# A mixture-of-experts layer after cross attention: one semaphore for an expert's gate and up weights, another for its down weights

## The chip, the cores and the metric

One Trainium2 chip, one core. The metric is the device time of one execution in microseconds (us), the median of several runs.

## The reference

The input x is 8 sequences of 256 tokens with 512 features. The block adds two gated branches to it. The first is cross attention of the normalised x (32 query heads, 8 key/value heads of 16) to a context. The second is a mixture of 32 experts, on the normalised sum; each of the 2048 tokens uses its 8 best experts. Cut to the core:

```python
x = x + tanh(g_xattn[0]) * xattn(layernorm(x), ctx_512, ctx_512)
x = x + tanh(g_ffn[0]) * ffn(layernorm(x), router_w, w_gate, w_up, w_down)

# ffn: B, S, H, E, K, I = (2, 256, 512, 32, 8, 192)
probs = softmax(x @ router_w.T)
rw, sel = top_k(probs, K)
rw = rw / sum(rw, axis=-1, keepdims=True)
def body(acc, operand):
    e, wg, wu, wd = operand
    w_e = sum(where(sel == e, rw, 0), axis=-1)
    h = silu(x @ wg) * (x @ wu)
    return acc + h @ wd * w_e[:, None], None
```

## The kernel before

The kernel runs in two halves. The attention half goes over the 8 sequences, and works out the router's choice and the place of every (token, expert) pair on the way; GpSimd scatters each token's number to its place (`scatter`, L509 to L521) and reads the finished list back (L561). The expert half then works through tiles of 128 rows that belong to one expert, at least 3 tiles for each expert and 144 in this run's loops. For every tile GpSimd gathers the rows from DRAM (`gather`, L572, six tiles ahead of their use), TensorE transposes them (`transpose_x`, L842), multiplies them by the expert's gate and up weights (`gate_up`, L856, L860, L865), transposes the hidden rows (L848) and multiplies by the down weights (`down`, L881, L885), and GpSimd adds the result to its tokens' rows in DRAM (`add_rows`, L575; the first add of an expert waits until the adds before it have landed).

Weights and activations are split into a high part in the fp32r type and a low part with what is left, so an expert's weights are used as four tiles: `gu_hi`, `gu_lo` (in the memory of `qT`, so the trace shows the name qT) and `dn_hi`, `dn_lo` (in the memory of `kT`). ScalarE makes the high parts: `split_gu_hi` (L1009) in the last tile of the expert before the last, `split_dn_hi` (L1013) in the first tile of the expert before. VectorE makes the low parts: `split_gu_lo` in two halves (L1399), the second of which raises `gu_split`, and `split_dn_lo` (L1405), which raises `dn_split`. The second half of L1399 and L1405 both stand in the first tile of the expert before. In that tile VectorE does, in order: hT_hi and hT_lo (L1429, L1431), L1399, xT_lo (L1412), two small copies (L1413, L1414), h (L1420), L1405. TensorE's `down` needs hT_hi and hT_lo, and its `transpose_h` needs h.

The raw weights lie in two slots each of `w_gu` and `w_dn`. SyncE (SP) loads them in `load_expert` (L410 to L418): three DMAs of 384 KB (gate, up and down), a wait for all three on `w_in`, and then it raises `w_ready`, on which `split_gu_hi` waits. Experts 0 and 1 are loaded at once. The load of each later expert waits until both splits of the expert two before it are done:

```python
with sp.Fori(1, E // 2) as n:
    for slot in range(2):
        sp.wait_ge(gu_split, n * 2 + (slot - 1))
        sp.wait_ge(dn_split, n * 2 + (slot - 1))
        load_expert(n * 2 + slot, slot)
```

The order in which every engine works is written out by hand; there is no scheduler.

Of the kernel before, what the change touches and what calls it, by code (L numbers as in the profile page):

```python
# [22 lines left out]
def flamingo_block(nc, x, ctx, g_xattn, g_ffn, router_w, w_gate, w_up, w_down, out):  # L23
    B, S, D = x.shape
    E, _, I = w_gate.shape
    DH = D // HEADS
    G = HEADS // KV_HEADS
# [8 lines left out]
    IH = I // 2  # L36
# [18 lines left out]
    with ExitStack() as stack:  # L55
# [6 lines left out]
        def sem(name):  # L62
            return stack.enter_context(nc.semaphore(name))
# [151 lines left out]
        places_back = sem("places_back"); chosen_ready = sem("chosen_ready")  # L215
        turned_ps = sem("turned_ps"); turned = sem("turned")
        tiles_ps = sem("tiles_ps"); tiles_ready = sem("tiles_ready")
        w_in = sem("w_in"); w_ready = sem("w_ready")
        gu_hi_ready = sem("gu_hi_ready"); dn_hi_ready = sem("dn_hi_ready")
        gu_split = sem("gu_split"); dn_split = sem("dn_split")  # L220
        xhi_ready = sem("xhi_ready"); hthi_ready = sem("hthi_ready"); y_open = sem("y_open")
# [8 lines left out]
        def wait(eng, s, value):  # L230

            if not isinstance(value, int) or value > 0:
                eng.wait_ge(s, value)
# [51 lines left out]
        def rounds(eng, body):  # L285

            body(Round(0, 0))
            with eng.Fori(0, (B - 4) // 2) as n:
                body(Round(2 * n + 1, 1, n))
                body(Round(2 * n + 2, 0, n + 1))  # L290
            for b in range(B - 3, B + 1):
                body(Round(b, b % 2))
# [27 lines left out]
        def of_slot(t, e, width, stride=None):  # L320

            return t[:, bass.ds((e & 1) * (stride or width), width)]
# [18 lines left out]
        @block.sync  # L341
        def _(sp):
            def cut(t, b, n):

                return t[bass.ds(b * S, n * S), :] if not isinstance(b, int) else t[b * S:(b + n) * S, :]

            xf = x.rearrange("b s d -> (b s) d")
            cf = ctx.rearrange("b s d -> (b s) d")

            def load_x(b, q):  # L350
                sp.dma_start(x_in[q][:, :, :], cut(xf, b, 1).rearrange(batch_rows, p=P)).then_inc(x_loaded[q], 16)
                sp.dma_start(ctx_in[q][:, :, :], cut(cf, b, 1).rearrange(batch_rows, p=P)).then_inc(x_loaded[q], 16)

            def load_res(b, q):
                sp.dma_start(x_res[q][:, :, :], cut(xf, b, 1).rearrange(batch_rows, p=P)).then_inc(res_loaded[q], 16)

            def insert_max(b, q):

                wait(sp, t_free, b)
                for half in range(2):  # L360
                    for part in range(2):
                        at = STK * half + 3 * DH + part
                        sp.dma_start(qT[q][at:at + 1, :, :].bitcast(F32),
                                     maxT[HEADS * part + half:HEADS * (part + 1):2, :].bitcast(F32)).then_inc(max_rows, 16)

            load_x(0, 0)
            sp.dma_start(router_sb[:, :], router_w).then_inc(consts_in, 16)
            sp.dma_start(gates_in[:, 0:1], g_xattn.partition_broadcast(P)).then_inc(consts_in, 16)
            sp.dma_start(gates_in[:, 1:2], g_ffn.partition_broadcast(P)).then_inc(consts_in, 16)
            load_x(1, 1)  # L370
            load_res(0, 0)

            sp.wait_ge(consts, 1)

            part = 2 * P // 4
            for n, stored in enumerate(x1_stored + rows_stored):
                sp.dma_start(rows_d[SPARE + n * part:SPARE + (n + 1) * part, :], zeros[0:part, :]).then_inc(stored, 16)

            def load_after(b, q):

                wait(sp, staged, (b - 1) * GROUPS)
                wait(sp, v_copied, b - 1)
                load_x(b, q)

            load_after(2, 0)
            insert_max(T_PRE, 0)

            def body(r):
                b, q = r.b, r.q
                if not r.first:  # L390

                    wait(sp, x1_ready, b * GROUPS)
                    sp.dma_start(cut(acc_d, b - 1, 1).rearrange(batch_rows, p=P),
                                 x1[1 - q][:, :, :]).then_inc(x1_stored[1 - q], 16)
                if not r.tail_only and not r.last:
                    load_res(b + 1, 1 - q)
                if not (isinstance(b, int) and b + 3 >= B):
                    load_after(b + 3, 1 - q)
                if not r.first:

                    wait(sp, w_rows, b)
                    sp.dma_start(cut(rows_d, b - 1, 1).rearrange(batch_rows, p=P),
                                 rows_sb[1 - q][:, :, :]).then_inc(rows_stored[1 - q], 16)
                if not r.tail_only and not r.last:
                    insert_max(r.t("M") + 1, 1 - q)

            rounds(sp, body)


            def load_expert(e, slot):  # L410
                one = (slice(e, e + 1) if isinstance(e, int) else bass.ds(e, 1))
                gu = w_gu[:, slot * GU_W:(slot + 1) * GU_W].rearrange("p (n w) -> p n w", n=2)
                for n, w in enumerate((w_gate, w_up)):
                    sp.dma_start(gu[:, n, :], w[one].rearrange("o (p c) i -> p (o c i)", p=P)).then_inc(w_in, 16)
                sp.dma_start(w_dn[:, slot * WD_W:(slot + 1) * WD_W],
                             w_down[one].rearrange("o (p c) n -> p (o c n)", p=IH)).then_inc(w_in, 16)
                sp.wait_ge(w_in, (e + 1) * 48)
                sp.sem_inc(w_ready, 1)  # L418

            load_expert(0, 0)  # L420
            load_expert(1, 1)
            with sp.Fori(1, E // 2) as n:
                for slot in range(2):

                    sp.wait_ge(gu_split, n * 2 + (slot - 1))
                    sp.wait_ge(dn_split, n * 2 + (slot - 1))
                    load_expert(n * 2 + slot, slot)


            sp.wait_ge(moe_done, 1)  # L430
            out_rows = out.rearrange("b s d -> (b s) d")
            for n in range(COPIES):
                rows = slice(n * T // COPIES, (n + 1) * T // COPIES)
                sp.dma_start(out_rows[rows, :], acc_d[rows, :]).then_inc(out_done, 16)
            sp.wait_ge(out_done, COPIES * 16)
# [478 lines left out]
        def _(act):  # L914
# [95 lines left out]
                         of_slot(w_gu, e, GU_W).rearrange("p (n c i) -> p c n i", c=DC, n=2)).then_inc(gu_hi_ready, 1)  # L1010

            def split_dn_hi(e):
                act.copy(of_slot(dn_hi, e, WD_W, SLOT), of_slot(w_dn, e, WD_W)).then_inc(dn_hi_ready, 1)  # L1013

            def rows_hi(i):
# [10 lines left out]
            def tile(i, first_splits=None, last_splits=None):  # L1026
                p, other, slot = act.snap(i & 1), act.snap((i + 1) & 1), act.snap(i & 7)
                silu(i + 1, other)
                rows_hi(i + 2)
                if first_splits is not None:  # L1030
                    split_dn_hi(first_splits)
                if last_splits is not None:
                    split_gu_hi(last_splits)

                act.wait_ge(y_open, i + 1)
                act.copy(add_idx[:, bass.ds(slot, 1)], tile_tokens[:, bass.ds(i, 1)])
                act.wait_ge(y_full, i + 1)
                act.copy(y_ring[:, bass.ds(slot * D, D)], s_exp_both[:, bass.ds(p * (2 * S), D)]).then_inc(y_free, 1)  # L1038
# [3 lines left out]
            act.activation(silu_g[:, 0:1], gates[:, 0:1], ACT.Silu)  # L1042
            split_gu_hi(0)
            split_dn_hi(0)
            split_gu_hi(1)
            act.wait_ge(turned_ps, 1)
# [430 lines left out]
```

## Time and profile before

| what | us |
|---|---|
| median of 3 runs | 1124.09 (1122.62 to 1125.69) |
| the profiled execution's own time | 1125.93 |
| its span in the trace | 1124.2 |
| attention half, first scatters | 0 to about 440 |
| last scatters, lists, first gathers | about 440 to 495 |
| expert tiles | about 495 to 1101 |
| last adds and the copy to the output | about 1101 to 1124 |

Of the span TensorE's matmuls are busy for 86%, VectorE for 65%, GpSimd for 54% and ScalarE for 49%. Stretches are given in us from the span's start. A row of a timeline gives start, duration, engine, line, operation, output<-inputs and count, and in brackets how long the engine sat idle before it and what ended that. "SPq" is SP's queue, which issues DMAs and waits.

### The profile page before, as it was taken

To read this page: it belongs to the slowest core of one execution; us is meant where nothing else is said; L and a number is where in the kernel's file an instruction comes from. 1 tells how busy PE (TensorE), PEld (TensorE's weight loads), DVE (VectorE), ACT (ScalarE), POOL (GpSimd) and SP (SyncE) were. 2 spreads that over 40 slices of the span, in tenths; PEclk is the share of its full clock that TensorE was granted. 3 is DMA by queue.
4 is the path that set the end of the run, shared out by engine and by line. 5 is a ranking of instruction groups with operands and counts; after the bars stand their busy time and mean duration, and the time that the engine had idled before them with its cause. 6 is when DMAs were issued, how large, how long until landed. Compare 5 with 4: busy or idle time off the path is not lost.

```text
span 1124.2 us, 27397 instructions
## 1 busy us (share of the span) xinstructions
PE 970.8 (86%) x6188; PEld 804.3 (72%) x6189; DVE 732.8 (65%) x1834; ACT 551.6 (49%) x1249; POOL 609.7 (54%) x569
## 2 busy tenths in 40 slices
PE   4799796988879773179999999999999999999991
PEld 4566574656657342169899989898989988999881
DVE  7777876777776625346667676676767677666651
ACT  4578574756756451024445444454444454444430
POOL 5220334435453446546667666666666666666661
PEclk9798897989888885589999999999999999999996
DMA  3202202020110103248888988898898988888676
GB/s 111 74 2 64 84 20 67 20 63 22 40 60 3 42 21 100 75 120 186 178 187 184 215 205 174 202 184 210 167 214 171 211 203 178 197 180 175 126 117 176
DMA packets 62589, 141.27 MB, mean 126 GB/s; under 512 B 12080, under 2 KB 14640, under 8 KB 62416
## 3 DMA queue, kind: packets, MB, share of 16 engines
q0 software_dynamic: 36928, 79.56, 36.6%
q1 hardware_dynamic: 25616, 61.19, 17.1%
q8 instruction: 19, 0.31, 0.1%
q14 instruction: 26, 0.21, 0.1%
HBM read 92.37 MB, written 52.00 MB: 128 GB/s over the span
## 4 chain that ended last, share of the span: by engine, by line
PE 55%; POOL 2%; issue 1%; DMA 1%; DVE 0%; ACT 0%; POOLq 0%; ACTq 0%
PE s_exp L881 12%; PE s_max L856 9%; PE s_max L865 9%; PE s_max L860 9%; PE s_exp L885 6%; PE t_ps L842 6%; PE o_ps L848 3%; POOL places L520 2%; DMA acc<-q_stage,add_idx 0%; PE tq_ps L833 0%; DMA probs<-expert_rows,tile_tokens 0%; DMA token_of<-places 0%; POOL acc L575 0%; ACT xT_hi L1019 0%; PE tk_ps L828 0%
## 5 line engine op out<-in xcount | busy, mean ns | idle before, releaser
L575 POOL DMA_INDIRECT acc<-q_stage,add_idx x144 | 238.1, 1654 | 132.2 <-DMA acc<-q_stage,add_idx 58.0
L572 POOL DMA_INDIRECT probs<-expert_rows,gather_idx x142 | 170.2, 1199 | 79.5 <-issue 46.0
L1136 DVE TENSOR_REDUCE maxima<-s_max 128x2 f32<-128x512 f32 x240 | 156.5, 687 | 47.5 <-PE s_max L671 36.8
L943 ACT ACTIVATE probs<-s_exp 128x512 f32<-128x512 f32 x256 | 144.3, 608 | 65.4 <-PE s_exp L688 64.0
L1023 ACT ACTIVATE silu_g<-s_max (+1 forms) x145 | 48.0, 331 | 252.6 <-PE s_max L865 252.6
L881 PE MATMUL s_exp<-kT,hT_hi 96*128 x576 | 169.6, 416 | 0.1
L1412 DVE TENSOR_TENSOR xT_lo<-t_ps,xT_hi 128x512 fp32r<-128x512 f32 x146 | 100.8, 690 | 104.3 <-ACT xT_hi L1019 104.3
L520 POOL DMA_INDIRECT places<-token_of_row,place x128 | 125.4, 979 | 49.6 <-issue 37.0
L865 PE MATMUL s_max<-qT,xT_lo 128*128 (+1 forms) x580 | 138.7, 361 | 0.0
L688 PE MATMUL s_exp<-qT,kT 128*128 128x512 f32 x256 | 113.1, 491 | 22.6 <-DMA qT<-maxT 15.2
L856 PE MATMUL s_max<-qT,xT_hi 128*128 (+1 forms) x580 | 128.3, 343 | 1.2 <-ACT xT_hi L1019 1.0
L860 PE MATMUL s_max<-qT,xT_hi 128*128 (+1 forms) x580 | 126.4, 339 | 0.0
L1038 ACT COPY q_stage<-s_exp x144 | 84.7, 588 | 76.0 <-PE s_exp L885 76.0
L671 PE MATMUL s_max<-kT,qT 128*128 128x256 f32 x448 | 98.9, 326 | 26.2 <-DVE maxima L1136 25.5
L483 POOL TENSOR_TENSOR q_stage<-xn,q_stage 128x256 fp32r<-128x256 f32 x32 | 23.4, 731 | 175.5 <-ACT k_stage L927 175.4
L856 PEld LDWEIGHTS s_max<-qT,xT_hi 128*128 128x128 f32 x580 | 104.6, 189 | 18.5 <-issue 7.8
L881 PEld LDWEIGHTS s_exp<-kT,hT_hi 96*128 96x128 f32 x576 | 97.7, 189 | 15.8 <-issue 1.9
L1420 DVE SCALAR_TENSOR_TENSOR h<-silu_g,w_tok,s_max (+1 forms) x145 | 83.1, 573 | 39.8 <-DVE gather_idx L1414 39.6
L860 PEld LDWEIGHTS s_max<-qT,xT_hi 128*128 128x128 f32 x580 | 104.5, 189 | 0.0
L671 PEld LDWEIGHTS s_max<-kT,qT 128*128 128x128 f32 x448 | 71.6, 207 | 39.9 <-DVE maxima L1136 27.9
L1429 DVE CAST hT_hi<-o_ps 96x256 fp32r<-96x256 f32 x144 | 59.9, 416 | 59.0 <-PE o_ps L848 58.7
L865 PEld LDWEIGHTS s_max<-qT,xT_lo 128*128 128x128 f32 x580 | 95.6, 190 | 0.0
(180 smaller groups left out, 1601.8 us busy)
## 6 DMA issues: line engine op xcount, KB each, us to landing
w_gu<-in_L_ffn_w_gate SPq DMA_DIRECT2D x32, 384.0 KB
w_gu<-in_L_ffn_w_up SPq DMA_DIRECT2D x32, 384.0 KB
w_dn<-in_L_ffn_w_down SPq DMA_DIRECT2D x32, 384.0 KB
expert_rows<-rows_sb SPq DMA_DIRECT2D x8, 544.0 KB, 2.8
x_in<-in_x SPq DMA_DIRECT2D x8, 512.0 KB, 4.9
x_res<-in_x SPq DMA_DIRECT2D x8, 512.0 KB, 4.5
acc<-x SPq DMA_DIRECT2D x8, 512.0 KB, 3.3
out<-acc SPq DMA_DIRECT2D x8, 512.0 KB, 8.1
```

The costliest lines, as they stand in the source:

```text
L520: pool.indirect_dma_start(places_d, bass.IndirectOffsetOnAxis(place[q][:, at:at + 1].bitcast(U32), 0), token_of_row[q][:, c:c + 1], None). ...
L572: pool.indirect_dma_start(xg[slot], None, rows_d, bass.IndirectOffsetOnAxis(tokens.bitcast(U32), 0)).then_inc(x_got[slot], 16)
L575: pool.indirect_dma_start(acc_d, bass.IndirectOffsetOnAxis(tokens.bitcast(U32), 0), y[slot], None, compute_op=ALU.add).then_inc(y_sent[slo ...
L671: m = pe.matmul(s_max[u % 2][:, half * S:(half + 1) * S], qT[q][:, 2 * j + i, c * P:(c + 1) * P], kT[q][:, j, half, :], start=True, stop=True)
L688: pe.matmul(s_exp[half], kT[q][:, j, half, c * P:(c + 1) * P], qT[q][:, 2 * j:2 * j + 2, :], start=True, stop=True).then_inc(sexp_full, 1)
L856: pe.matmul(gu_ps[p][:, 0:2 * I], xT_hi[:, c * P:(c + 1) * P], slot_of(gu_hi, c * 2 * I, off, 2 * I), start=(c == 0), stop=False)
L860: pe.matmul(gu_ps[p][:, 0:2 * I], xT_hi[:, c * P:(c + 1) * P], slot_of(gu_lo, c * 2 * I, off, 2 * I), start=False, stop=False)
L865: m = pe.matmul(gu_ps[p][:, 0:2 * I], xT_lo[:, c * P:(c + 1) * P], slot_of(gu_hi, c * 2 * I, off, 2 * I), start=False, stop=(c == DC - 1))
L881: pe.matmul(y_ps[p], hT_hi[:, c * P:(c + 1) * P], slot_of(w, c * D, off, D), start=(c == 0 and w is dn_hi), stop=False)
L943: act.activation(probs[j % 2][:, c, half * 2 * S:(half + 1) * 2 * S], s_exp[half], ACT.Exp, scale=SCORE_SCALE).then_inc(sexp_free, 1)
L1136: dve.tensor_reduce(maxima[:, c, 4 * j + 2 * i:4 * j + 2 * i + 2], banks[u % len(banks)][:, :].rearrange("p (a s) -> p a s", a=2), AX.X, A ...
L1412: dve.tensor_tensor(xT_lo[:, :], xT_ps[:, :], xT_hi[:, :].bitcast(F32), ALU.subtract).then_inc(xt_ready, 1)
```

## The change

`load_expert` now waits by itself. It waits for `gu_split`, issues gate and up on `w_in`, waits for `dn_split`, and issues down on a semaphore of its own, `dn_in`. Then it waits for gate and up and raises `w_ready`, and waits for down and raises a new `dn_ready`. ScalarE's `split_dn_hi` waits on `dn_ready`.

```diff
-            def load_expert(e, slot):
+            def load_expert(e, slot, freed=None):
+                if freed is not None:
+                    sp.wait_ge(gu_split, freed)
                 one = (slice(e, e + 1) if isinstance(e, int) else bass.ds(e, 1))
                 gu = w_gu[:, slot * GU_W:(slot + 1) * GU_W].rearrange("p (n w) -> p n w", n=2)
                 for n, w in enumerate((w_gate, w_up)):
                     sp.dma_start(gu[:, n, :], w[one].rearrange("o (p c) i -> p (o c i)", p=P)).then_inc(w_in, 16)
+                if freed is not None:
+                    sp.wait_ge(dn_split, freed)
                 sp.dma_start(w_dn[:, slot * WD_W:(slot + 1) * WD_W],
-                             w_down[one].rearrange("o (p c) n -> p (o c n)", p=IH)).then_inc(w_in, 16)
-                sp.wait_ge(w_in, (e + 1) * 48)
+                             w_down[one].rearrange("o (p c) n -> p (o c n)", p=IH)).then_inc(dn_in, 16)
+                sp.wait_ge(w_in, (e + 1) * 32)
                 sp.sem_inc(w_ready, 1)
+                sp.wait_ge(dn_in, (e + 1) * 16)
+                sp.sem_inc(dn_ready, 1)
...
             with sp.Fori(1, E // 2) as n:
                 for slot in range(2):
-
-                    sp.wait_ge(gu_split, n * 2 + (slot - 1))
-                    sp.wait_ge(dn_split, n * 2 + (slot - 1))
-                    load_expert(n * 2 + slot, slot)
+                    load_expert(n * 2 + slot, slot, n * 2 + (slot - 1))
...
             def split_dn_hi(e):
+                act.wait_ge(dn_ready, e + 1)
                 act.copy(of_slot(dn_hi, e, WD_W, SLOT), of_slot(w_dn, e, WD_W)).then_inc(dn_hi_ready, 1)
```

SP's loop over the experts before, one load for each slot. ISA rows are register work and waits.

```order
L414 ISA [waits dn_split,gu_split]
L414 DMA w_gu<-in_L0_ffn_w_gate 128x768
L414 DMA w_gu<-in_L0_ffn_w_up 128x768
L415 DMA w_dn<-in_L0_ffn_w_down 96x1024
L417 ISA
L414 ISA [waits w_in,dn_split,gu_split]
```

The same place with the change:

```order
L416 ISA [waits gu_split]
L416 DMA w_gu<-in_L0_ffn_w_gate 128x768
L416 DMA w_gu<-in_L0_ffn_w_up 128x768
L419 DMA w_dn<-in_L0_ffn_w_down 96x1024 [waits dn_split]
L421 ISA
L423 REGISTER_ALU [waits w_in]
L416 ISA [waits dn_in,gu_split]
```

The wait on `dn_split` has moved from ahead of the gate's DMA to ahead of down's; the next load is still behind the landing of all three.

ScalarE in the first tile of an expert before, from the high part of the rows to the high part of the down weights:

```order
L1019 CAST xT_hi<-t_ps 128x512 [waits gu_full,xt_full]
L1013 REGISTER_ALU x2
L1013 ISA
L1013 COPY kT<-w_dn 96x1024
L1036 ISA [waits y_open]
```

And with the change:

```order
L1023 CAST xT_hi<-t_ps 128x512 [waits gu_full,xt_full]
L1016 REGISTER_ALU
L1017 REGISTER_ALU [waits dn_ready]
L1017 REGISTER_ALU
L1017 ISA
L1017 COPY kT<-w_dn 96x1024
L1040 ISA [waits y_open]
```

One register instruction and one wait came in ahead of the copy; nothing else on this engine moved, and TensorE, VectorE and GpSimd have the same rows as before.

## Rows read from the trace of the kernel before

**Rows 1.** The chain of work that ended last, shares of the span by engine.
```profile
PE 55%; POOL 2%; issue 1%; DMA 1%; DVE 0%; ACT 0%; POOLq 0%; ACTq 0%
```

**Rows 2.** Windows: us, busy time of each engine (instructions), granted clock, DMA share, GB/s.
```profile
500.00:1100.00 600.00, 599.68 (x3412) 541.15 (x3410) 405.59 (x943) 276.65 (x629) 402.79 (x282) 1.00 0.84 184
```

**Rows 3.** Who waited for whom, TensorE, 495 to 1124: total us, times, longest.
```profile
PE s_max L856 <- issue: 0.2, 1, 0.2
```

**Rows 4.** Who waited for whom, whole span: ScalarE's waits for weights.
```profile
ACT qT L1009 <- SPq L418: 11.4, 2, 8.2
```

**Rows 5.** Timeline: the start, 440 to 480 us.
```profile
440.30 0.48 SPq L414 DMA_DIRECT2D w_gu<-in_L_ffn_w_gate  x1
...
446.86 1.47 ACT L1009 CAST qT<-w_gu 128x1536 fp32r<-128x1536 f32 x1 [8.16 <-SPq L418]
...
449.23 0.95 POOL L520 DMA_INDIRECT places<-token_of_row,place  x1 [3.70 <-issue]
...
452.48 1.47 ACT L1009 CAST qT<-w_gu 128x1536 fp32r<-128x1536 f32 x1 [3.20 <-SPq L418]
...
456.26 1.83 DVE L1399 TENSOR_TENSOR qT<-w_gu,qT 128x768 fp32r<-128x768 f32 x2 [0.25 <-DVE pad_token L1380]
...
474.51 0.59 ACT L1047 COPY xnT<-tk_ps 128x512 f32<-128x512 f32 x1 [20.56 <-PE tk_ps L828]
```

**Rows 6.** Who waited for whom, SP's queue.
```profile
SPq L426 <- DVE kT L1405: 324.7, 30, 33.3
```

**Rows 7.** Timeline: one load's issue, and ScalarE's first use of it.
```profile
903.81 0.34 SPq L414 DMA_DIRECT2D w_gu<-in_L_ffn_w_gate  x1
926.10 1.48 ACT L1009 CAST qT<-w_gu  x1
```

**Rows 8.** L418, the raising of `w_ready`, for that load.
```profile
L418 SPq EVENT_SEMAPHORE  x1: 17/17/17, 910.5 to 910.5; - x1
```

**Rows 9.** Timeline around an expert's first tile, 662 to 668 us.
```profile
662.75 0.60 PE L842 MATMUL t_ps<-ident,probs 128*128 128x128 f32 x4
...
663.29 1.03 DVE L1399 TENSOR_TENSOR qT<-w_gu,qT  x1
...
663.89 1.05 ACT L1013 CAST kT<-w_dn  x1
...
665.70 1.22 DVE L1405 TENSOR_TENSOR kT<-w_dn,kT  x1
665.87 1.91 POOL L572 DMA_INDIRECT probs<-expert_rows,gather_idx  x1 [0.96 <-DVE gather_idx L1414]
...
667.13 0.34 SPq L414 DMA_DIRECT2D w_gu<-in_L_ffn_w_gate  x1
667.41 0.33 ACT L1023 ACTIVATE silu_g<-s_max  x1 [1.82 <-PE s_max L865]
```

**Rows 10.** Single lines, 494 to 1100: count, duration in ns (min/median/max), first and last start.
```profile
L1399 DVE TENSOR_TENSOR qT<-w_gu,qT x61: 942/959/1033, 494.9 to 1060.9; - x60, 128x768 fp32r<-128x768 f32 x1
...
L1405 DVE TENSOR_TENSOR kT<-w_dn,kT x31: 1210/1218/1235, 497.5 to 1063.3; - x30, 96x1024 fp32r<-96x1024 f32 x1
...
L1013 ACTq ALU_OP  x60: 35/36/38, 495.2 to 1040.0; - x60
```

**Rows 11.** Windows of two tiles, from L881 to L881: an expert's first, and a plain one.
```profile
663.12:667.62 4.50, 4.44 (x27) 3.86 (x25) 4.05 (x9) 2.60 (x6) 3.33 (x2) 1.00 0.75 132
671.79:675.97 4.18, 4.18 (x27) 3.83 (x26) 2.28 (x7) 1.49 (x4) 2.76 (x3) 1.00 1.08 239
```

**Rows 12.** Window from the first tile's L881 to the last tile's.
```profile
494.91:1098.73 603.82, 603.50 (x3435) 544.72 (x3434) 409.42 (x951) 278.87 (x633) 404.21 (x283) 1.00 0.84 183
```

**Rows 13.** Groups by line and form, VectorE, 494 to 1100: busy us, mean ns, idle before.
```profile
L1399 DVE TENSOR_TENSOR qT<-w_gu,qT x60 | 59.0, 984 | 0.0
```

**Rows 14.** Gathers (L572), 495 to 1100: duration in ns, and landing time from issue.
```profile
L572 POOL DMA_INDIRECT probs<-expert_rows,gather_idx x140: 977/982/1941, 497.6 to 1085.6; - x140
...
DMA to landing us min/median/max: 3.6/4.4/7.3
```

More of the change, by code:

```diff
@@ L217, in flamingo_block @@
         tiles_ps = sem("tiles_ps"); tiles_ready = sem("tiles_ready")
-        w_in = sem("w_in"); w_ready = sem("w_ready")
+        w_in = sem("w_in"); w_ready = sem("w_ready"); dn_in = sem("dn_in"); dn_ready = sem("dn_ready")
         gu_hi_ready = sem("gu_hi_ready"); dn_hi_ready = sem("dn_hi_ready")
```

## The prediction

> **What bounds the kernel now.** I read the chain of waits first, then the windows, then who waits for whom, and last the timeline around one load. The chain lies on TensorE for 55% of the span [rows 1]; that is the expert half. The window over nearly all of that half shows TensorE's matmuls busy for 599.68 of 600 us at the full granted clock [rows 2], and from 495 us to the end TensorE waited once, for 0.2 us [rows 3]. So a gain in this half must shorten TensorE's own sequence. The change moves loads, so the next question is who waits for a load. ScalarE's L1009 is the first reader of every load, 32 of them, and it waited for `w_ready` twice only, 11.4 us in all [rows 4]. Both waits lie at 446.86 and 452.48 us, for experts 0 and 1 [rows 5]. For the other 30 no wait is shown. The reverse is long: SP waited 324.7 us in 30 waits for VectorE's L1405 to free a slot [rows 6]. The slot is freed late, but the load is wanted much later still.
>
> How much later: of the 30 loads in the loop I took the one with the least time between issue and first use. It was issued at 903.81 us and first read at 926.10, 22.3 us later [rows 7]; all of it had landed at 910.5 [rows 8], 15.6 us ahead of the reader.
>
> **The change, part by part.**
>
> *Gate and up issued sooner.* In the first tile of an expert the second half of L1399 frees the gate/up slot and L1405 the down slot. At the tile of 663 us L1399 ends at 663.29 + 1.03 = 664.32, L1405 at 665.70 + 1.22 = 666.92, and gate is issued at 667.13, 0.21 us behind that [rows 9]. With the change gate goes 0.21 us behind L1399, at about 664.5, that is 2.6 us sooner. Down still waits for L1405 and goes at about 667.1 rather than 0.9 us behind gate. The reader had 15.6 us to spare in the tightest case, so 30 loads x 2.6 us sooner give 0 on the path. What hides it is TensorE's own work; were the spare time gone, 2.6 us for each expert would be the most to be had.
>
> *Two semaphores.* `w_ready` comes when gate and up have landed. In the loop this is again time that nobody waits for: 0. At the start the first L1009 can begin sooner than 446.86, by at most 2 us or so, since gate and up are two thirds of a load that was issued from 440.30 on; the second likewise by at most 2 us [rows 5]. But ScalarE then waits 20.56 us for TensorE's L828, and VectorE, which reads the high parts, comes to L1399 at 456.26 right behind its own list work [rows 5], with both high parts long made. What comes last here is GpSimd's row of 16 scatters, which L828 and all behind it wait for. Saving: 0. The load of expert 2 goes about 1.2 us sooner beside these scatters: 0 too.
>
> *What SP gets.* Each load has one more wait ahead of down, one more behind and one more raising of a semaphore. The next load is still behind the landing of everything, about 7 us after the issue, and SP then waited for the next slot for 10.8 us on average (324.7 / 30) [rows 6]. Nothing of SP's queue becomes late: 0.
>
> *What ScalarE gets.* In the first tile of an expert one register instruction of about 36 ns [rows 10] and a wait that has been met for over 10 us, ahead of L1013. Behind it stand the copy for L1405, the add's index and the copy of y. L1013 ended at 664.94, L1405 began at 665.70, 0.76 us later, and ScalarE then sat idle for 1.82 us until TensorE released its next work [rows 9]. 0.04 us fits in both. With no cover it would be 30 x 0.036 = 1.1 us, the upper bound; the lower bound is 0.
>
> *The traffic moves against its neighbours.* This is the part whose price the trace doesn't show directly. From L881 to L881 a plain tile takes 4.18 us, and the one with L1399 and L1405 in it, here, 4.50 [rows 11]. The 143 intervals between the tiles' first down matmuls take 603.82 us [rows 12]; 143 x 4.18 = 597.7, so everything that delays tiles, loads, splits and all, costs 6.1 us in the whole half. What costs it is VectorE: in an expert's first tile L1399 and L1405 stand ahead of the casts of h on which the next down matmuls wait. A gain above 6.1 us isn't to be had there, and that bound would take the splits themselves away. How long these splits take moves a little: the halves of L1399 take 942 to 1033 ns and L1405 1210 to 1235 [rows 10]; 60 halves take 59.0 us, 984 ns each [rows 13]. If the moved traffic changes GpSimd's phase so that all 60 halves are at the short end, 60 x 0.042 = 2.5 us are gained, and at the long end 60 x 0.049 = 2.9 us are lost. I take 0, since no row ties the phase to the weights, and keep -2.5 and +2.9 for the range.
>
> The start has a gap of 3.70 us in GpSimd's scatters at 445.5, on the chain and with no releaser [rows 5]. It begins before the first load has landed, and that load is issued as before, so I take 0; it is why I wouldn't be sure of the last microsecond at either side.
>
> The sum: 0 + 0 + 0 + 0 + 0 = 0 on the profiled execution's 1125.93 us (span 1124.2 and 1.7 around it). That execution stands 1.8 us above the median of the runs, 1124.09, so the forecast for the median is 1124.1 us. A measurement of this kernel can tell about 0.3%, 3.4 us, from no change.
>
> **The rivals.**
>
> *GpSimd's DMA instructions come to hold VectorE up (slower).* In the tile above GpSimd's gather L572 took 1.91 us where it began inside VectorE's L1405 [rows 9]; its median is 0.98 [rows 14]. So the two engines do hinder each other, and here VectorE came first. If the earlier loads delay the landing of the adds, and so GpSimd, the order can turn: the gather begins first, and L1405 stands still behind it for up to 0.98 us, in the one tile where VectorE has no slack. 30 x 0.98 = 29 us: 1153. It decides as soon as GpSimd's instruction starts ahead of VectorE's in most of the first tiles. Against it: of the 61 and 31 executions of L1399 and L1405, with GpSimd busy for two thirds of the window [rows 2], none is stretched by more than 0.09 us [rows 10]. Chance 0.03.
>
> The Trainium skill has a rule for this (SBUF — State Buffer, Who interferes with whom): an instruction of VectorE with two SBUF inputs and one of GpSimd that reads SBUF share a port, and whichever starts first keeps it for its whole duration. By that rule alone the sum would hold these 29 us for an unlucky phase; on VectorE's side the trace doesn't bear it out, with 0.09 us at most.
>
> *The gathers are held up by the weights (slower).* Gate and up now start 2.6 us sooner, right ahead of the gather at 665.87. Its rows are transposed four tiles after L842 at 662.75 [rows 9], so at about 662.75 + 4 x 4.18 = 679.5, 13.6 us after the gather's start, and the slowest gather took 7.3 us to land [rows 14]. It would take a landing near 13.6 us before TensorE waits; then every expert loses what is above that, say 1 to 3 us, 30 to 90 us in all (at 1 us, 1154). For it: the DMA engines are busy for 0.84 of the stage [rows 2]. Against it: the same bytes have flowed 2.6 us later beside the same gathers without one wait of TensorE. Chance 0.01.
>
> *The first tile gets shorter (faster).* Were the loads' traffic a cause of the 6.1 us, part of it would go: 1118.0 at the very best, 1121.6 with the short splits. Only the first is beyond the 0.3%. Chance 0.03.
>
> *The change doesn't move the loads.* It would be so if SP were still waiting for the load before when `gu_split` comes. Against it: the wait ahead of the loads ended with L1405 in all 30 [rows 6]. The time would be the same 1124.1. Chance 0.01.
>
> **How the numbers follow.** Nothing reaches TensorE: 0.92, and with the loads unmoved 0.01, so 0.93 for within 0.3%. Slower 0.03 + 0.01 = 0.04, faster 0.03. For the range the bounds of the unknown costs, -2.5 and +2.9 us, aren't expected in full; I take about 2 us either side, which also covers the spread of the runs shown (1122.62 to 1125.69): 1122.0 to 1126.2.
>
> **What the changed profile would show.** The gate's DMA 0.2 us behind L1399 and some 2.6 us ahead of down's issue; the reader L1009 waiting for `w_ready` at the start only, with the first wait 1 to 2 us under 8.16; L1017, the down copy, with no wait in the loop; L881's first to last start in 603 to 605 us; TensorE busy for 599 of 600 us. The forecast is wrong if TensorE shows waits of 0.5 us or more in the tiles at an expert's start, or if the distance of the first to the last L881 moves by over 3 us; where L1399 or L1405 grow beyond 1.1 and 1.3 us, it was the first rival.

## The result, and the profile after

| | before | with the change |
|---|---|---|
| median | 1122.62 us (5 runs, 1119.95 to 1125.69) | 1146.97 us (5 runs, 1140.81 to 1147.48) |
| ratio | | 1.0218, 95% interval 1.0188 to 1.0248 |
| profiled execution: own time, span | 1125.93, 1124.2 us | 1140.81, 1139.1 us |

The change makes the kernel 24 us slower at the median. The profiled execution happens to be the shortest of the five, so its trace shows 14.9 us of the difference.

Nearly all of it lies in the expert half. These are the windows of the kernel with the change over the same 600 us as [rows 2], and from the first tile's down matmuls (now L884) to the last tile's, as [rows 12]:

```profile
500.00:1100.00 600.00, 588.52 (x3316) 528.55 (x3315) 395.76 (x919) 271.50 (x612) 378.50 (x276) 0.99 0.79 180
493.28:1113.83 620.55, 609.07 (x3435) 547.36 (x3434) 408.97 (x950) 279.76 (x633) 389.36 (x283) 0.99 0.79 178
```

The 144 tiles take 620.55 us instead of 603.82, 16.7 more; the start is 1.6 us shorter (493.28 against 494.91) and the end 0.2 us (25.3 against 25.5), which makes the 14.9. TensorE's matmuls, busy for 599.68 of 600 us before, are now busy for 588.5. Over the 144 tiles TensorE was idle for 11.5 us (620.55 - 609.07) instead of 0.3, and as many matmuls as before took 5.6 us longer, at a mean granted clock of 0.99 instead of 1.00. The DMA engines are even less busy, 0.79 of the time instead of 0.84.

Who waited for whom, from 495 us on, with the change. First TensorE and GpSimd ("POOL"; L578 is the add, L575 the gather), then, from the whole span, SP's queue and ScalarE's wait for weights:

```profile
POOL acc L578 <- DMA acc<-q_stage,add_idx: 78.7, 20, 6.6
...
POOL acc L578 <- PE t_ps L845: 61.8, 19, 6.3
...
PE t_ps L845 <- DMA probs<-expert_rows,gather_idx: 10.7, 11, 3.0
```

```profile
SPq L416 <- DVE qT L1403: 305.8, 30, 32.8
...
SPq L419 <- DVE kT L1409: 48.4, 29, 2.0
```

```profile
ACT qT L1012 <- SPq L422: 10.3, 2, 7.1
```

In the trace of before the same stretch has these for GpSimd (L575 is the add there), and no wait of TensorE for a gather [rows 3]:

```profile
POOL acc L575 <- DMA acc<-q_stage,add_idx: 58.0, 46, 4.0
...
POOL acc L575 <- PE t_ps L842: 11.7, 27, 1.1
```

So the waits for weights are what the prediction said they would be. ScalarE waits for `w_ready` twice, at the start only, and SP now waits for the two slots apart. What is new is that TensorE waits for gathers, 11 times, and that GpSimd's waits ahead of an add have become few and long. The waits that are put down to TensorE's L845 are, as I read them, of the same kind: ahead of an add the code waits for landings and for `y_free`, not for these transposes, and the longest, 6.3 us, ends 9.2 us after the add before it (598.34 to 607.51), as the others do.

One such place. GpSimd and SP with the change, from 553 us:

```profile
554.79 1.58 POOL L578 DMA_INDIRECT acc<-q_stage,add_idx  x1 [0.30 <-issue]
556.68 0.98 POOL L575 DMA_INDIRECT probs<-expert_rows,gather_idx  x1 [0.30 <-issue]
564.22 1.58 POOL L578 DMA_INDIRECT acc<-q_stage,add_idx  x1 [6.57 <-DMA acc<-q_stage,add_idx]
566.11 0.98 POOL L575 DMA_INDIRECT probs<-expert_rows,gather_idx  x1 [0.30 <-issue]
```

```profile
553.63 0.34 SPq L416 DMA_DIRECT2D w_gu<-in_L_ffn_w_gate  x1
...
556.17 0.34 SPq L419 DMA_DIRECT2D w_dn<-in_L_ffn_w_down  x1
```

And the same place of an expert before, where the gate's DMA goes at 667.13 [rows 9]:

```profile
663.33 1.58 POOL L575 DMA_INDIRECT acc<-q_stage,add_idx  x1 [0.81 <-issue]
...
669.12 1.58 POOL L575 DMA_INDIRECT acc<-q_stage,add_idx  x1 [1.34 <-DMA acc<-q_stage,add_idx]
```

The add issued at 663.33 is the last of its expert, and the next one, at 669.12, is the first of the following expert, which must wait for it to land (the code has it wait for this one add and for the one four tiles back, not for those between). Before, the weights' traffic began 3.8 us after that last add and the first add could go 5.8 us after it. With the change gate and up go 1.2 us ahead of the last add (553.63 against 554.79), down 1.4 us behind, and the first add goes 9.4 us after it. GpSimd works in order, so the gather at 566.11 stood behind this wait.

The other experts show the same. From an expert's last add to the next one's first it took 6.1 us at the median before (5.5 to 7.2, 30 experts) and 8.0 us with the change (5.5 to 9.8). The last add landed in 4.7 to 5.5 us before, where the trace has its landing (24 of the 30). With the change it landed in 6.4 to 8.9 us where gate was issued between 0.8 us behind it and 4.5 us ahead of it (19 experts), and in 5.0 to 6.7 us where gate was issued 5.5 us or more ahead (9 experts). The landing times of the adds (min/median/max), before and with the change, each over the whole span:

```profile
DMA to landing us min/median/max: 4.6/5.2/7.6
```

```profile
DMA to landing us min/median/max: 4.5/5.3/9.3
```

The median hardly moved; the maximum did. That longest one is an expert's last add but one (issued at 1012.48, gate 0.5 us behind it), for which the next expert doesn't wait; of the last adds the slowest is the one with 8.9 us.

Where it ends, at 821 to 831 us with the change:

```profile
821.70 1.77 POOL L575 DMA_INDIRECT probs<-expert_rows,gather_idx  x1 [0.30 <-issue]
...
830.16 1.08 PE L845 MATMUL t_ps<-ident,probs 128*128 128x128 f32 x4 [2.96 <-DMA probs<-expert_rows,gather_idx]
```

This gather's rows are the ones that the transposes at 830.16 need. TensorE was through with its earlier work 2.96 us before, at 827.20, which is 5.5 us after the gather's start; the rows were there 8.5 us after it. Before, the gather at 665.87 started 13.9 us ahead of its transposes, and TensorE didn't wait. Taking every gather's start and the start of the transposes of its rows from the two timelines, the least distance is 11.0 us before and 4.3 us with the change. Between one tile's down matmuls and the next's, 8 of the intervals with the change are longer than 5 us (5.02, 6.32, 5.70, 6.49, 5.72, 7.72, 5.42, 5.22); over 4.18 us each they cost 14.2 us of the 16.7. Before, the longest was 4.60.

Two of the eight, 5.72 and 5.42, hold no wait at all. They stand behind TensorE's two longest waits, 2.10 and 2.96 us, and TensorE was busy throughout, at a lower granted clock:

```profile
754.00:759.72 5.72, 5.72 (x27) 5.16 (x26) 2.27 (x6) 1.26 (x3) 2.23 (x3) 0.70 0.54 117
830.89:836.31 5.42, 5.42 (x26) 4.76 (x25) 2.26 (x6) 1.26 (x3) 2.08 (x2) 0.74 0.40 90
```

From 831 to 833 us it was 0.50, the lower of the clock's two levels, 1.2 instead of 2.4 GHz. These two tiles cost 2.8 us of the 14.2 on top of the waits. Behind the third longest wait, 1.93 us, the tile took 4.18 us at 1.00.

### The profile page after: what moved, and what is told of

It reads as the page before. It is cut to its first block, busy times and chain, and to the rows that moved or that the text cites. A ratio compares the mean times of both kernels' runs of the same rounds, so it can differ in the third digit from the quotient of the medians.

```text
span 1139.1 us, 27429 instructions
## 1 busy us (share of the span) xinstructions
PE 974.0 (86%) x6188; PEld 806.3 (71%) x6189; DVE 731.3 (64%) x1834; ACT 552.1 (48%) x1249; POOL 595.1 (52%) x569
## 4 chain that ended last, share of the span: by engine, by line
PE 34%; DMA 11%; issue 8%; POOL 3%; POOLq 3%; ACT 1%; DVE 0%; DVEq 0%; ACTq 0%
PE s_exp L884 7%; PE s_max L859 6%; PE s_max L863 6%; PE s_max L868 5%; DMA probs<-expert_rows,gather_idx 5%; DMA acc<-q_stage,add_idx 5%; PE t_ps L845 4%; PE s_exp L888 4%; POOLq L608 2%; PE o_ps L851 2%; POOL places L523 2%; POOL acc L578 1%; POOL probs L575 1%; ACT qT L1012 0%; PE tq_ps L836 0%
## 5 line engine op out<-in xcount | busy, mean ns | idle before, releaser
L578 POOL DMA_INDIRECT acc<-q_stage,add_idx x144 | 240.5, 1670 | 188.7 <-DMA acc<-q_stage,add_idx 78.7
L575 POOL DMA_INDIRECT probs<-expert_rows,gather_idx x142 | 153.0, 1078 | 56.0 <-issue 39.2
L884 PE MATMUL s_exp<-kT,hT_hi 96*128 x576 | 170.6, 418 | 0.2 <-DVE hT_hi L1433 0.2
L859 PEld LDWEIGHTS s_max<-qT,xT_hi 128*128 128x128 f32 x580 | 106.0, 192 | 19.0 <-issue 7.4
L674 PE MATMUL s_max<-kT,qT 128*128 128x256 f32 x448 | 97.1, 321 | 25.5 <-DVE maxima L1140 24.9
L884 PEld LDWEIGHTS s_exp<-kT,hT_hi 96*128 96x128 f32 x576 | 98.5, 191 | 14.9 <-issue 1.1
L863 PEld LDWEIGHTS s_max<-qT,xT_hi 128*128 128x128 f32 x580 | 105.5, 191 | 0.3 <-issue 0.2
L845 PE MATMUL t_ps<-ident,probs 128*128 128x128 f32 x584 | 89.5, 276 | 17.2 <-DMA probs<-expert_rows,gather_idx 10.7
L1023 ACT CAST xT_hi<-t_ps 128x512 fp32r<-128x512 f32 x146 | 84.9, 582 | 28.0 <-PE t_ps L845 22.1
```

The source lines that it names most:

```text
L575: pool.indirect_dma_start(xg[slot], None, rows_d, bass.IndirectOffsetOnAxis(tokens.bitcast(U32), 0)).then_inc(x_got[slot], 16)
L578: pool.indirect_dma_start(acc_d, bass.IndirectOffsetOnAxis(tokens.bitcast(U32), 0), y[slot], None, compute_op=ALU.add).then_inc(y_sent[slo ...
L845: m = pe.transpose(xT_ps[:, c * P:(c + 1) * P], xg[slot][:, c * P:(c + 1) * P], ident[:, :])
L859: pe.matmul(gu_ps[p][:, 0:2 * I], xT_hi[:, c * P:(c + 1) * P], slot_of(gu_hi, c * 2 * I, off, 2 * I), start=(c == 0), stop=False)
L863: pe.matmul(gu_ps[p][:, 0:2 * I], xT_hi[:, c * P:(c + 1) * P], slot_of(gu_lo, c * 2 * I, off, 2 * I), start=False, stop=False)
L884: pe.matmul(y_ps[p], hT_hi[:, c * P:(c + 1) * P], slot_of(w, c * D, off, D), start=(c == 0 and w is dn_hi), stop=False)
```

## The experiments

The theory formed from these traces: the earlier gate and up transfers slow the landing of each expert's last add; GpSimd waits for that landing at the next expert's first add; its spare time per tile is small (4.18 us less 0.98 + 1.58 for gather and add and 2 x 0.30 between them, so 1.0 us); it falls behind, and in the end gathers come too late for TensorE. The "before" in each comparison is the kernel before, run beside them; its median was 1121.97 us beside runs 1 to 4 (19 runs) and 1122.35 us beside runs 5 to 8 (31 runs).

**1. The semaphores without the early issue.** The change with both slot waits ahead of gate again:

```diff
                 if freed is not None:
                     sp.wait_ge(gu_split, freed)
+                    sp.wait_ge(dn_split, freed)
...
-                if freed is not None:
-                    sp.wait_ge(dn_split, freed)
```

> The change with one part undone: two semaphores, dn_ready and ScalarE's new wait stay, but SP waits for both slots ahead of gate, as before. Theory (the earlier gate and up transfers slow the landing of each expert's last add, for which GpSimd waits at the next expert's first add, and GpSimd falls behind until TensorE waits for gathers): the time of before, 1120 to 1125 us, no TensorE wait for a gather between 500 and 1100 us. Rival A (the cost is in the added waits and register work of ScalarE and SP): it stays at 1140 to 1147 us.

Measured: 1122.12 us (10 runs), ratio 1.0008 (0.9987 to 1.0029). From 495 to 1100 us TensorE waits twice, for 0.2 us each, on no gather. The second semaphore, `dn_ready`, and the waits of ScalarE and SP cost nothing that can be measured.

**2. The early issue without the semaphores.**

```diff
-                             ...).then_inc(dn_in, 16)
-                sp.wait_ge(w_in, (e + 1) * 32)
+                             ...).then_inc(w_in, 16)
+                sp.wait_ge(w_in, (e + 1) * 48)
                 sp.sem_inc(w_ready, 1)
-                sp.wait_ge(dn_in, (e + 1) * 16)
-                sp.sem_inc(dn_ready, 1)
...
-                act.wait_ge(dn_ready, e + 1)
```

> The other part alone: gate and up issued early, but one semaphore and one wait for all three, no dn_ready. Theory: as slow as the change, 1140 to 1148 us, with adds landing in up to 9 us and TensorE waiting some 10 us on gathers. Rival A: back to 1120 to 1125 us.

Measured: 1146.56 us (4 runs), ratio 1.0205 (1.0166 to 1.0245), the whole slowdown. TensorE's wait, from 495 us on:

```profile
PE t_ps L843 <- DMA probs<-expert_rows,gather_idx: 16.6, 13, 2.8
```

Together the two runs put the cost on the moment at which gate and up are issued.

**3. The early issue with few bytes.** The change, with gate and up cut for the experts from 2 on:

```diff
+                cols = slice(0, GU_W // 2 if freed is None else 128)
                 for n, w in enumerate((w_gate, w_up)):
-                    sp.dma_start(gu[:, n, :], ...
+                    sp.dma_start(gu[:, n, cols], ...[:, cols]).then_inc(w_in, 16)
```

> The change with every wait and every issue in place, but gate and up of the experts from 2 on cut from 768 to 128 columns, one sixth of the bytes (it leaves out most of these experts' weights; the numbers that flow are stale ones). Theory, where the bytes at that moment do it: 1119 to 1124 us, adds landing in 5 to 6.5 us at most, no TensorE wait. Rival B (the early instant itself, the issue beside VectorE's and GpSimd's work, or the order of waits on SP, whatever the bytes): 1138 to 1147 us.

Measured: 1120.66 us (10 runs), ratio 0.9997 (0.9970 to 1.0025). The adds' landing times from 500 to 1050 us:

```profile
DMA to landing us min/median/max: 4.7/5.0/5.8
```

All instructions and waits of the change are there, at the same place; with a sixth of the early bytes there is no cost. From an expert's last add to the next one's first it took 6.2 us at the median, against 6.1 before. The instant and the instructions are innocent, the traffic isn't.

**4. More bytes early, in the kernel before.**

```diff
                     sp.wait_ge(gu_split, n * 2 + (slot - 1))
+                    for k, w in enumerate((w_gate, w_up)):
+                        sp.dma_start(x_in_both[:, k * 768:(k + 1) * 768],
+                                     w[bass.ds(n * 2 + slot, 1)]...).then_inc(w_in, 16)
                     sp.wait_ge(dn_split, n * 2 + (slot - 1))
                     load_expert(n * 2 + slot, slot)
...
-                sp.wait_ge(w_in, (e + 1) * 48)
+                sp.wait_ge(w_in, (e + 1) * 48 if isinstance(e, int) else e * 80 + 16)
```

> The kernel before, with its loads where they were, and 768 KB more for each expert, loaded into an idle buffer as soon as gu_split comes, that is where the change has its gate and up. Theory: adds land late again, GpSimd falls behind, at least as slow as the change: 1140 to 1200 us, since the load that follows also stays. Rival C (the slowdown needs the real weights' slots or the late down transfer): under 1130 us.

Measured: 1176.29 us (4 runs), ratio 1.0503 (1.0479 to 1.0527). TensorE's waits from 495 us on:

```profile
PE t_ps L845 <- DMA probs<-expert_rows,gather_idx: 33.2, 23, 4.3
```

From last add to first it took 8.9 us at the median.

**5. The control: the same extra bytes behind down.** The two extra DMAs stand in `load_expert`, after the one of down.

> The control for the run with 768 KB more issued early: the same 768 KB more, issued right behind down instead. Theory: the add that the next expert's first add waits for was issued about 4 us ahead of this traffic and is hardly touched; the extra bytes slow adds and gathers that nobody waits for at once, so clearly faster than the early one, 1122 to 1140 us. Rival (the total of bytes decides, not their moment): the same time as with the early extra, within 5 us.

Measured: 1122.76 us (10 runs), ratio 0.9992 (0.9970 to 1.0014). 768 KB more for each of 30 experts cost 54 us when they go at `gu_split` and nothing when they go some 4 us later. In the control the adds land as late as in the change, at the median much later, from 500 to 1050 us:

```profile
DMA to landing us min/median/max: 4.6/6.8/9.6
```

So late landings alone are harmless. The 14 longest of them are each an expert's first or second add; the last adds landed in 4.6 to 5.6 us (20 of the 30 have a landing in the trace), and from last to first it took 5.9 us. It matters whether the late one is an expert's last.

**6. Half the dose.** The change, with only gate issued early; up waits for `dn_split` with down.

```diff
                 for n, w in enumerate((w_gate, w_up)):
+                    if n == 1 and freed is not None:
+                        sp.wait_ge(dn_split, freed)
                     sp.dma_start(gu[:, n, :], ...
-                if freed is not None:
-                    sp.wait_ge(dn_split, freed)
```

> The change with half its dose: gate goes as soon as its slot is free, up only together with down. Theory: landing of the last add grows by less; GpSimd's spare time per expert (about 1 us for each of 4.5 tiles) takes more of it up, so between: 1123 to 1135 us. Rival B (the early instant, not the bytes): 1140 to 1147 us.

Measured: 1124.55 us (10 runs), ratio 1.0037 (1.0002 to 1.0073), at the lower end of what was expected. The runs are spread as in no other kernel here: seven between 1121.25 and 1127.33, and 1132.52, 1134.59 and 1143.94 (the ratio leaves the last one out). In its profiled execution the last adds with a load beside them landed in 6.0 to 7.2 us, and from last to first it took 7.1 us at the median, between the 6.1 of before and the 8.0 of the change. No gather came late, with 8.4 us as the least distance between a gather and its transposes, against 11.0 before.

**7. The traffic of the change, without the wait.** Odd experts add to a second accumulator, so the first add of an expert needs only the adds of the expert before the last, and these are covered by the wait on the add four tiles back:

```diff
-                    pool.wait_ge(y_sent[(p - 1) % 8], m * 16 + opens + (0 if p == 0 else 16))
+                    if gathers < 8:
+                        pool.wait_ge(y_sent[(p - 1) % 8], m * 16 + opens + (0 if p == 0 else 16))
...
-                act.copy(add_idx[:, bass.ds(slot, 1)], tile_tokens[:, bass.ds(i, 1)])
+                act.copy(add_idx[:, bass.ds(slot, 1)], tile_tokens[:, bass.ds(i + (e & 1) * TILE_COLS, 1)])
```

(`acc` has twice its rows, and the second half of `tile_tokens` holds the same tokens plus that offset. The two halves of `acc` aren't summed.)

> The change, with odd experts' adds going to a second accumulator (its rows are zeroed in the attention half), so that the first add of an expert no longer waits for the last adds of the expert before, but only for the add four tiles back. The odd experts' share is left out of the output, since the two aren't summed. The traffic and its moments stay. Theory (the wait for the add is the way the delay takes): 1117 to 1125 us, TensorE without waits, gathers and adds landing as late as in the change at single places. Rival D (the gathers are slowed by the traffic themselves): 1138 to 1147 us.

Measured: 1122.50 us (10 runs), ratio 1.0006 (0.9984 to 1.0029). TensorE waited five times from 495 to 1100 us, 1.3 us in all, each time for VectorE's `hT_hi`. What remains of GpSimd's waits for an add:

```profile
POOL acc L581 <- DMA acc<-q_stage,add_idx: 12.4, 5, 4.1
```

The gathers here still take up to 7.6 us to land, and the least distance of a gather to its transposes is 12.9 us. The traffic's direct effect on gathers costs nothing; the way leads through the wait for the add. The expectation that single adds would land as late as in the change missed: the longest took 7.2 us from 500 to 1050 us. With GpSimd on time, fewer of them fall into the load: here gate was issued 0.7 us or more behind the last add in 27 of 28 experts, with the change it was issued ahead of it in 26 of 28, by up to 6.9 us.

**8. The loads later still.** The kernel before, with a wait on `ht_ready` that puts each load from expert 3 on about 5 us further back (experts 2 and 3 are loaded ahead of this loop):

```diff
                     sp.wait_ge(dn_split, n * 2 + (slot - 1))
+                    start = sp.value_load(lists[0:1, bass.ds(n * 2 + (LIST_START + slot - 3), 1)], ...)
+                    sp.wait_ge(ht_ready, start + 3)
                     load_expert(n * 2 + slot, slot)
```

> The kernel before, with each load issued some 5 us later still, behind the hidden rows of the third tile of the expert in which the slots come free. Theory: the traffic then meets adds in mid-expert, for which nobody waits, if the expert has four tiles or more; with three tiles it meets the last add. TensorE was not waiting before, so no gain: 1120 to 1125 us with 4 tiles and more in most experts; 1126 to 1140 if the short experts are enough to put GpSimd behind. No rival expects a gain over 0.3%.

Measured: 1121.07 us (10 runs), ratio 0.9996 (0.9975 to 1.0017). The adds landed in up to 9.8 us here, from 500 to 1050 us, again without a cost. There is room on the later side, and nothing to be gained.

No run was faster than the kernel before by more than its interval. Runs 1, 5, 7 and 8 take the same time as it, with other work or waits in them; none is better.

## Why the prediction was wrong

The forecast was 1124.1 us with 0.93 on no change; 1146.97 was measured.

*Right.* TensorE bounds the expert half and nobody there waits for weights: ScalarE's two waits stayed two, 11.4 us before and 10.3 now. Gate left as early as worked out: in the place shown 2.5 us ahead of down (553.63 against 556.17). The two semaphores, SP's waits and ScalarE's wait cost 0: run 1 shows it for all of them together. The gap in GpSimd's scatters stayed, 3.83 us against 3.70.

*Wrong: "The traffic moves against its neighbours", taken as 0 with -2.5 to +2.9 us as its bounds.* The step priced the moved traffic only through VectorE's durations. These were no cost: the halves of L1403 take 943 to 1029 ns, as [rows 10]. What the traffic did was to lengthen the landing of the one add of each expert that GpSimd waits for, from 4.7 to 5.5 us to as much as 8.9, and the cost of that is 24 us. The row that would have warned stands in the view of waits: GpSimd waited 58.0 us, 46 times, for an add to land. I passed over it since GpSimd was off the chain.

*Wrong in its test: "The gathers are held up by the weights".* The victim was named rightly, and the time, 1154 with 1 us for each expert, came near, by luck: 1 us was picked as a size, and the trace has 11 waits of TensorE, 10.7 us in all. Its way was wrong too: in run 7 the same weights flow beside the gathers at the same moment, and nothing is lost; the gathers are late because GpSimd issues them late. The rival got a chance of 0.01, because I compared one gather's landing (7.3 us at most) with its lead (13.6 us). The lead isn't given anew for each gather. It is GpSimd's stock, and GpSimd can fill it up by 1.0 us a tile only. With 144 / 32 = 4.5 tiles for an expert it regains 4.6 us. Two adds with a gather between them go 1.58 + 0.30 + 0.98 + 0.30 = 3.2 us apart when nothing waits. Before, the first add went 6.1 us after the last one at the median, so 2.9 us were lost for each expert, less than 4.6: the stock was full again every time. In the place shown with the change it went 9.4 us after, 6.3 us lost, and at the median over all experts 8.0, which is 4.8 lost, more than is regained. Run 6 with 7.1 us (3.9 lost) stays below 4.6 and run 4 with 8.9 us (5.7 lost) lies well above. It doesn't run away either. A GpSimd that is behind issues the last add deeper inside the load, at first with a longer landing, but where gate was 5.5 us or more ahead the next add came only 5.8 to 7.6 us after it, so that GpSimd could catch up a little. As I read it, the loss bounds itself. The argument "the same bytes have flowed 2.6 us later beside the same gathers" was the weakest, since it matters which add they meet: runs 4 and 5 differ only in where the extra bytes go, and by 54 us.

*The first rival, GpSimd's instructions holding up VectorE (1153, chance 0.03),* gave nearly the measured time by another way. Its opening clause, that the earlier loads delay the adds and so GpSimd, is what happened; its price, L1405 standing still for 0.98 us, isn't. The longest L1409, the same instruction, took 1.27 us:

```profile
L1409 DVE TENSOR_TENSOR kT<-w_dn,kT x31: 1207/1221/1272, 495.8 to 1078.3; - x30, 96x1024 fp32r<-96x1024 f32 x1
```

What is argued and not shown: the threshold of 4.6 us as a number. It is worked out from one mean tile count, while experts here have three to six tiles; run 6, just below it, the change, just above, and run 7, without the wait, agree with it. How the DMA engines divide their time between the weights and the adds, so that one add lands 4 us later, no trace here shows. The Trainium skill (DMA: Bandwidth & Descriptors, Issuing engines are not separate DMA queues) states that DMAs started by the scalar, sync or gpsimd engine run on the same 16 DMA engines and interleave. That SP's loads lengthen GpSimd's adds is in line with it: the adds' longest landing is 5.8 us with few bytes beside them (run 3) and 9.6 with many (run 5).

## What to carry to other kernels

A transfer that nobody waits for isn't free to move. Ask which transfer it will now run beside, and whether that one has somebody waiting. For an engine off the chain that works in order and runs ahead of the one on it, add up its work and its waits over a whole period and compare with the period: the lead that it shows at one place is a stock, which a small loss in each period empties. When nobody waits for a load, the time to issue it is the one at which it disturbs least; here that is behind the last add of an expert.

## What the runs showed of the hardware

An indirect add of 128 rows of 2 KB lands in 5.2 us at the median, and in up to 9.3 when a load of 1.15 MB starts within about 1 us of it. A load that started 5.5 us or more ahead of an expert's last add left it at 5.0 to 6.7 us, one that started 2.1 us or more behind it at 4.7 to 5.5. The total moved doesn't tell: 768 KB more for each of 30 experts, issued behind down, left the time at 1122.76 us, although the adds' median landing rose from 5.2 to 6.8 us.

A wait of TensorE can cost more than its length: behind waits of 2.10 and 2.96 us the next tile took 5.72 and 5.42 us instead of 4.18, at a granted clock of 0.70 and 0.74; behind one of 1.93 us it took 4.18 us at 1.00.
